# Linear attention in a fused two-layer kernel: row tiles for the products of keys and queries, two masked copies of q, and a new order of a chunk

### What is the reference?

```python
q = _feature_map(x @ wq + bq).reshape(b, t, H, D)      # H = 16, D = 16
k = _feature_map(x @ wk + bk).reshape(b, t, H, D)
v = (x @ wv + bv).reshape(b, t, H, D)
def step(carry, qkv):
    S, z = carry
    qt, kt, vt = qkv
    S = S + jnp.einsum('bhd,bhe->bhde', kt, vt)
    z = z + kt
    num = jnp.einsum('bhd,bhde->bhe', qt, S)
    den = jnp.einsum('bhd,bhd->bh', qt, z)[..., None] + EPS
    return ((S, z), num / den)
_, outT = jax.lax.scan(step, (S0, z0), (qT, kT, vT))
out = jnp.moveaxis(outT, 0, 1).reshape(b, t, e)
return out @ wo + bo
```

### What does the change do?

Each of the eight product matmuls of a chunk (four before) now contracts over 32 rows, two heads, in place of 128, and streams 256 columns: two copies of the queries, in which either the odd or the even heads are zero. Four such tiles lie one under the other in the array (`tile_position`), and each writes a PSUM bank of its own. ScalarE makes the two copies, by a scale per partition, where VectorE made a block of eight. The four strips of the output are formed together: first all four state matmuls, later all sixteen masked products. The step is reordered: the products of new come first, and both masks right after them on VectorE; k and v are copied by GpSimd under separate semaphores, k one chunk earlier.

```diff
--- before.py
+++ after.py
@@ -44,7 +44,7 @@
 _at = 0
 for _name, _width in (("ident", P), ("ones", P), ("before", P), ("upto", P), ("mask_q", P), ("mask_k", P),
                       ("iota", P), ("part", 1), ("headof", NE), ("blockdiag", NE * 17), ("tile_of", T * NE),
-                      ("expert", NE), ("expert_base", NE)):
+                      ("expert", NE), ("expert_base", NE), ("first_heads", 1), ("second_heads", 1)):
     CONSTS[_name] = (_at, _at + _width)
     _at += _width
 N_CONSTS = _at
@@ -72,6 +72,8 @@
     put("tile_of", np.repeat(np.arange(T), NE)[None, :])
     put("expert", np.arange(NE)[None, :])
     put("expert_base", np.arange(NE)[None, :] * CAP1)
+    put("first_heads", p // DH % 2 == 0)
+    put("second_heads", p // DH % 2 == 1)
     return c
 
 
@@ -1793,8 +1795,12 @@
         bias = s.sb("bias", [P, D], F32)
         kc = [s.sb(f"kc{i}", [P, HG, P], F32) for i in range(2)]
         vp = [s.sb(f"vp{i}", [P, H, 32], F32) for i in range(2)]
-        qblk = s.sb("qblk", [P, HG, NE, P], F32)
-        masked = [s.sb(f"masked{i}", [P, HG, NE, P], F32) for i in range(2)]
+
+        PAIR = 2
+        ROWS = PAIR * DH
+        TILES = P // ROWS
+        q_one = [s.sb(f"q_one{i}", [P, HG, PAIR, P], F32) for i in range(2)]
+        masked = [s.sb(f"masked{i}", [P, TILES, HG, PAIR, P], F32) for i in range(2)]
         k_tok = [s.sb(f"k_tok{i}", [P, HG, P], F32) for i in range(2)]
         state = s.sb("state", [P, HG, NE, 32], F32)
         outT = s.sb("outT", [P, G4, P], F32)
@@ -1803,17 +1809,17 @@
         oT = s.sb("oT", [P, DC, P], F32)
         y = s.sb("y", [P, D], F32)
         zeros = s.sb("zeros", [P, 2 * NE * 32], BF16)
-        ps_a = [s.ps(f"ps_a{i}", [P, NE, P]) for i in range(HG)]
+        ps_a = s.ps("ps_a", [P, TILES, HG, PAIR, P])
         ps_out = s.ps("ps_out", [P, G4, P])
         ps_s = s.ps("ps_s", [P, HG, NE, 32])
         ps_tok = s.ps("ps_tok", [P, H, 32])
 
         ps_o = ps_tok[:, 0:DC * P // 32].rearrange("p (k n) e -> p k (n e)", k=DC)
         ps_x = s.ps("ps_x", [P, 2, D])
-        names = ("w_in", "ready", "copied", "q_ok", "a_ok", "masked_ok", "k_turned", "k_ok", "out_ok", "outT_ok",
+        names = ("w_in", "ready", "k_copied", "v_copied", "q_ok", "a_ok", "masked_ok", "k_turned", "k_ok", "out_ok", "outT_ok",
                  "state_in", "state_ok", "turned", "den_ok", "o_ok", "o_turned", "oT_ok", "y_ok", "y_sum", "y_done",
                  "x_ok")
-        (w_in, ready, copied, q_ok, a_ok, masked_ok, k_turned, k_ok, out_ok, outT_ok, state_in, state_ok, turned,
+        (w_in, ready, k_copied, v_copied, q_ok, a_ok, masked_ok, k_turned, k_ok, out_ok, outT_ok, state_in, state_ok, turned,
          den_ok, o_ok, o_turned, oT_ok, y_ok, y_sum, y_done, x_ok) = (s.sem(n) for n in names)
         block = s.engines()
 
@@ -1848,13 +1854,13 @@
             pool.wait_ge(ready, 1)
 
             def step(b, old, now, new, newer, at):
+                if newer is not None:
+                    wait_apart(pool, k_turned, newer + 1, core.passed)
+                    pool.tensor_copy(kc[at][:], kT[:, :, ds(newer * P, P)]).then_inc(k_copied, 1)
                 if new is not None:
-                    other = 1 - at
-
                     wait_apart(pool, state_in, new + 1, core.passed)
-                    pool.tensor_copy(kc[other][:], kT[:, :, ds(new * P, P)])
-                    pool.tensor_copy(vp[other][:, :, 0:DH].rearrange("p (a h) e -> p a h e", a=1),
-                                     v[:, ds(new, 1), :].rearrange("p a (h e) -> p a h e", h=H)).then_inc(copied, 1)
+                    pool.tensor_copy(vp[1 - at][:, :, 0:DH].rearrange("p (a h) e -> p a h e", a=1),
+                                     v[:, ds(new, 1), :].rearrange("p a (h e) -> p a h e", h=H)).then_inc(v_copied, 1)
                 if old is not None:
                     wait_apart(pool, y_done, old + 1, core.passed)
                     pool.tensor_tensor(core.x[:, ds(old, 1), :], core.x[:, ds(old, 1), :],
@@ -1865,18 +1871,23 @@
         @block.scalar
         def _(act):
             def step(b, old, now, new, newer, at):
+                if newer is not None:
+                    act.wait_ge(a_ok, newer + 1)
+                    for n, heads in enumerate(("first_heads", "second_heads")):
+                        act.activation(q_one[at][:, :, n], qT[:, :, ds(newer * P, P)], ACT.Identity,
+                                       scale=core.c(heads)).then_inc(q_ok, 1)
+                if old is not None:
+
+                    act.wait_ge(y_ok, old + 1)
+                    act.wait_ge(o_turned, old + 1)
+                    act.activation(oT[:], ps_o, ACT.Copy).then_inc(oT_ok, 1)
                 if now is not None:
 
                     act.wait_ge(turned, now + 1)
                     act.wait_ge(out_ok, now + 1)
                     act.activation(outT[:], ps_out[:], ACT.Copy).then_inc(outT_ok, 1)
-                if old is not None:
-
-                    act.wait_ge(y_ok, old + 1)
-                    act.wait_ge(o_turned, old + 1)
-                    act.activation(oT[:], ps_o, ACT.Copy).then_inc(oT_ok, 1)
                 if new is not None:
-                    act.wait_ge(k_turned, new + 1)
+                    act.wait_ge(k_turned, new + 3)
                     act.activation(k_tok[1 - at][:], ps_x[:, 0].rearrange("p (g t) -> p g t", g=HG), ACT.Copy)\
                         .then_inc(k_ok, 1)
 
@@ -1888,6 +1899,7 @@
                 dve.memset(vp[i][:, :, DH:DH + 1], 1.0)
                 dve.memset(vp[i][:, :, DH + 1:], 0.0)
             dve.memset(zeros[:], 0.0).then_inc(ready, 1)
+            dve.sem_inc(masked_ok, 2)
             dve.wait_ge(w_in, 32)
 
             def first(b):
@@ -1897,18 +1909,18 @@
                 dve.memset(state[:], 0.0).then_inc(state_ok, 1)
 
             def step(b, old, now, new, newer, at):
-                def mask(hg):
-                    dve.wait_ge(a_ok, new * HG + hg + 1)
-                    dve.tensor_tensor(masked[1 - at][:, hg], ps_a[hg][:],
-                                      core.c("upto").unsqueeze(1).broadcast_to([P, NE, P]), ALU.mult)\
-                        .then_inc(masked_ok, 1)
-
+                if new is not None:
+                    dve.wait_ge(a_ok, new + 3)
+                    for half in range(2):
+                        tiles = slice(half * TILES // 2, (half + 1) * TILES // 2)
+                        dve.tensor_tensor(
+                            masked[1 - at][:, tiles].rearrange("p r g n t -> p (r g n) t"),
+                            ps_a[:, tiles].rearrange("p r g n t -> p (r g n) t"),
+                            core.c("upto").unsqueeze(1).broadcast_to([P, NE, P]), ALU.mult).then_inc(masked_ok, 1)
                 if now is not None:
                     dve.wait_ge(state_in, now + 3)
                     dve.tensor_tensor(state[:], ps_s[:], core.c("headof").unsqueeze(1).unsqueeze(3)
                                       .broadcast_to([P, HG, NE, 32]), ALU.mult).then_inc(state_ok, 1)
-                if new is not None:
-                    mask(0)
                 if old is not None:
                     dve.wait_ge(y_ok, old + 2)
 
@@ -1916,8 +1928,6 @@
                     dve.tensor_tensor(y[:], ps_x[:, 1], bias[:], ALU.add).then_inc(y_sum, 1)
                     dve.wait_ge(y_sum, old + 1)
                     dve.tensor_tensor(y[:], y[:], core.rows[:, 1, b, GATE_A], ALU.mult).then_inc(y_done, 1)
-                if new is not None:
-                    mask(1)
                 if now is not None:
                     dve.wait_ge(turned, now + 2)
                     dve.tensor_scalar(den[:], ps_tok[:, :, DH], DEN_EPS, None, ALU.add).then_inc(den_ok, 1)
@@ -1926,12 +1936,6 @@
                     dve.wait_ge(den_ok, now * 2 + 2)
                     dve.tensor_tensor(o[:], ps_tok[:, :, 0:DH], den[:].unsqueeze(2).broadcast_to([P, H, DH]),
                                       ALU.mult).then_inc(o_ok, 1)
-                if newer is not None:
-
-                    for hg in range(HG):
-                        dve.tensor_tensor(qblk[:, hg], qT[:, hg:hg + 1, ds(newer * P, P)].broadcast_to([P, NE, P]),
-                                          core.c("headof").unsqueeze(2).broadcast_to([P, NE, P]), ALU.mult)\
-                            .then_inc(q_ok, 1)
 
             run(dve, first, step)
 
@@ -1941,6 +1945,8 @@
             pe.sem_inc(state_in, 2)
             pe.sem_inc(turned, 1)
             pe.sem_inc(y_ok, 1)
+            pe.sem_inc(a_ok, 2)
+            pe.sem_inc(k_turned, 2)
             pe.wait_ge(ready, 1)
             pe.wait_ge(w_in, 32)
 
@@ -1951,27 +1957,38 @@
                           stop=False, skip_group_check=True)
 
             def step(b, old, now, new, newer, at):
-                def products(hg):
-                    pe.wait_ge(q_ok, new * HG + hg + 1)
-                    for n in range(2):
```

(58 more changed lines are left out.)

### Where does the old version spend its time?

How to read it: one execution, slowest core, us unless ns; L and a number is a source line. 1 busy time by engine, 2 the same in 40 slices (tenths; PEclk the granted TensorE clock), 3 DMA queues, 4 the chain that set the end, 5 groups by cost and what they waited for, 6 DMA issues and landing times. The chain is left out here.

```text
span 4079.1 us, 84288 instructions
## 1 busy us (share of the span) xinstructions
PE 3494.4 (86%) x27311; PEld 1870.2 (46%) x27311; DVE 2409.2 (59%) x5524; ACT 1599.8 (39%) x3266; POOL 1706.1 (42%) x1117
## 2 busy tenths in 40 slices
PE   6868999999999999999999967527999579895993
PEld 3322444444444444444444446524555345554562
DVE  3448777777777777777777347673111666666013
ACT  2322666666666666666666621101221321111110
POOL 1221665655656566656566644002443231110203
PEclk8987999999999999999999978557999789995997
DMA  4441111111111111111111031104332100001333
GB/s 156 145 141 41 35 42 43 35 46 42 34 46 36 41 42 35 47 36 41 44 35 46 11 119 65 43 0 119 78 80 52 43 15 0 1 0 50 115 113 93
DMA packets 229279, 224.88 MB, mean 55 GB/s; under 512 B 88722, under 2 KB 198547, under 8 KB 222739
## 3 DMA queue, kind: packets, MB, share of 16 engines
q1 hardware_dynamic: 213522, 194.33, 16.1%
q0 software_dynamic: 15360, 25.44, 3.2%
HBM read 138.58 MB, written 80.35 MB: 54 GB/s over the span
## 5 line engine op out<-in xcount | busy, mean ns | idle before, releaser
L635 POOL TENSOR_TENSOR attention_probs<-attention_probs 128x1024 f32<-128x1024 f32 (+2 forms) x640 | 1228.8, 1920 | 868.6 <-PE attention_ps_o L772 868.6
L665 ACT ACTIVATE attention_probs<-attention_ps_s 128x512 f32<-128x512 f32 (+3 forms) x2560 | 1197.7, 538 | 838.2 <-PE attention_ps_s L747 466.1
L695 DVE TENSOR_REDUCE attention_chunk_max<-attention_ps_m 128x1 f32<-128x512 f32 x1536 | 1005.5, 686 | 247.4 <-PE attention_ps_m L793 245.3
L793 PE MATMUL attention_ps_m<-attention_k_stack,attention_q_stack 96*128 96x512 bf16 (+3 forms) x2560 | 878.4, 358 | 43.2 <-DMA attention_v_head<-v_rows 33.9
L743 PE MATMUL attention_ps_s<-attention_q_stack,attention_k_stack 99*128 99x512 bf16 (+3 forms) x2560 | 798.5, 351 | 40.3 <-issue 27.2
L772 PE MATMUL attention_ps_o<-attention_probs,attention_v_head 128*32 128x256 f32 (+1 forms) x9728 | 640.5, 366 | 0.7 <-ACT attention_probs L665 0.4
L691 DVE CUSTOM_DVE_ANT_0 attention_ps_m<-attention_ps_m,attention_mask_wide 128x128 f32<-128x128 f32 (+3 forms) x1024 | 500.2, 498 | 219.3 <-PE attention_ps_m L793 201.7
L793 PEld LDWEIGHTS attention_ps_m<-attention_k_stack,attention_q_stack 96*128 96x128 bf16 x2560 | 243.6, 97 | 458.4 <-DVE attention_chunk_max L695 184.0
L783 PE MATMUL attention_ps_o<-attention_probs,consts 128*32 128x256 f32 (+1 forms) x5120 | 415.5, 360 | 0.4 <-POOL attention_probs L635 0.4
L772 PEld LDWEIGHTS attention_ps_o<-attention_probs,attention_v_head 128*32 128x32 f32 x9728 | 264.4, 109 | 273.6 <-issue 111.2
L743 PEld LDWEIGHTS attention_ps_s<-attention_q_stack,attention_k_stack 99*128 99x128 bf16 x2560 | 247.5, 98 | 306.1 <-ACT attention_probs L665 144.7
(11 more groups left out here) (278 smaller groups left out, 3935.2 us busy)
## 6 DMA issues: line engine op xcount, KB each, us to landing
qk_parts<-project_parts SPq DMA_DIRECT2D x64, 384.0 KB, 3.0
heads_out<-attention_results_sb SPq DMA_DIRECT2D x256, 64.0 KB
out_heads<-heads_out SPq DMA_DIRECT2D x8, 2048.0 KB, 7.9
experts_w<-in_f_w SPq DMA_DIRECT2D x16, 1024.0 KB, 8.4
attention_q_stack<-qk_parts SPq DMA_DIRECT2D x32, 384.0 KB
attention_k_stack<-qk_parts SPq DMA_DIRECT2D x32, 384.0 KB
experts_w<-in_e_w SPq DMA_DIRECT2D x24, 512.0 KB, 4.7
v_rows<-project_v SPq DMA_DIRECT2D x8, 1024.0 KB, 4.0
```

What stands on the lines that cost most here:

```text
L635: pool.tensor_tensor(probs[:, to, :, lo:], probs[:, to, :, lo:], probs[:, k % RING_P, :, lo:], ALU.add).then_inc(pair_ok, 1)
L665: act.activation(probs[:, k % RING_P, a, left(k):], ps_s[(2 * k + a) % RING_S][:, left(k):], ACT.Exp, scale=float(DH) ** -0.5).then_inc(pr ...
L695: last = dve.tensor_reduce(to, ps_m[m % RING_M][:, 0:w], AX.X, ALU.max)
L793: pe.matmul(ps_m[m % RING_M][:, 0:w], qs[at][0:STACK, a, jq * P:(jq + 1) * P], ks[at][0:STACK, a, c * GROUP:c * GROUP + w], start=True, st ...
```

### How long did it take before?

| | us |
|---|---|
| median of 3 runs | 4081.42 |
| lowest, highest | 4077.68, 4083.18 |
| profiled execution, its own time | 4081.09 |
| span of the profiled execution | 4079.1 |
| TensorE busy | 3494.4 (86%) |
| VectorE busy | 2409.2 (59%) |
| GpSimd busy | 1706.1 (42%) |
| ScalarE busy | 1599.8 (39%) |

### What happened to the run time?

Change in run time: -2.9%.

| | before | after |
|---|---|---|
| median of 4 runs, us | 4082.3 | 3962.93 |
| lowest, highest, us | 4077.68, 4083.81 | 3955.77, 3973.35 |
| ratio, 95% interval | | 0.971 (0.9693 to 0.9727) |
| span of the profiled execution, us | 4079.1 | 3954.0 |

The change saves 119 us, 2.9%. In the two traces the linear stage runs from the load of its bias to the last addition to x: from 3328.8 to 3678.9 us before, from 3325.8 to 3553.8 us after, 350.1 and 228.0 us. Of the 125 us between the spans 122 lie there; the other 3 are a later start of the stage in the trace of before.

A forecast was written before the change was run, and what follows sets the result against it. TensorE was taken to bound the linear stage; 1.9 + 0.8 + 0.86 - 0.3 = 3.3 us a chunk over about 30 of 32 chunks gave 4081 - 100 = 3981 us, between 3950 and 4030, with 94% for faster.

The forecast's parts named there:

- products that are only serial: Linear stage products: the less favourable case of row tiles running serially with weight loads hidden, kernel about 4035 us.
- That TensorE bounds the stage: Steady linear stage: TensorE sets the pace, busy 91% at a granted clock of 1.00, VectorE 67%.
- The products, forecast at 1.5 us a chunk: Key-query products: four row tiles overlap, 3.44 us a chunk becomes 1.5 us (1.1 to 1.9), saving 1.9 us.
- a factor of 2.5: Overlap expected of row tiles, from eight column-tile records advancing by 0.35 us where serial would be 0.86 us.
- The strips, forecast to save 0.8 us a chunk: Output: state matmuls 0.86 us, strips 1.2 us, switches 0.2 us; 2.3 us instead of 3.1 us.
- The wait of 0.86 us for the masks: TensorE's wait in each chunk: 0.86 us goes because masks are made a step ahead.
- The terms against: Each chunk: 0.3 us added for the switch into row tiles and a wait on y before the turn of k.
- VectorE's relief: Query blocks, 2.35 us a chunk, leave VectorE for two short ScalarE copies; VectorE is off the path.
- the 4.5 us that VectorE has left in a chunk: VectorE's remaining work a chunk: 10.24 x 0.67 - 2.35 = 4.5 us, off the path.
- The sum: Linear stage: 1.9 + 0.8 + 0.86 - 0.3 = 3.3 us saved a chunk, 100 us over about 30 chunks.
- the two TensorE terms: Savings on TensorE a chunk: 1.9 us from the products and 0.8 us from state matmuls and strips.

### Why was the prediction right, and where its steps missed?

**The main cause.** The kernel went from 4082.3 to 3962.9 us because TensorE, which sets the pace of the linear stage, streams the products of keys and queries in four row tiles at once: 1.08 us a chunk in place of 3.44 us. With the same matmuls over the full array the kernel took 4030.6 us (the forecast had about 4035 us for products that are only serial), so the tiles carry some 71 of the 119 us, by the ratios. Joining the four strips of the output carries 38 us (3997.2 us with them undone). These two are the gain; the new order is worth 9 us at most. The parts need not add up to the whole, since each was undone with the others in place.

**That TensorE bounds the stage: right.** It was busy 91% of a steady stretch before and is 97% after, at a granted clock of 1.00 both times. So what was saved on TensorE was saved in the end.

**The products, forecast at 1.5 us a chunk: mechanism right, size too cautious.** They took 1.08 us, 3.3 times faster than the 3.55 us that the same sixteen records took over the full array. The forecast leaned on a factor of 2.5, read off eight column-tile records that stood between full-array matmuls, and added weight loads. That factor had changes of the tile shape in it: eight such records between full-array matmuls advanced by 0.35 us, thirty-two in a row took 1.01 us in the changed kernel, 0.25 us for eight. And nothing had to be added for weight loads: the sixteen of the products span 0.75 us and lie under the products' 1.08 us. With all tiles in one row group the overlap went, and the products took 3.64 us. The Trainium skill, "TensorE: Matmul & The Clock Gate", Part 3, says that matmuls overlap when they lie in distinct row groups, and gives 3.07 times for four tiles of 32 rows and 512 columns. These runs agree, with 3.3 times at 256 columns.

**The strips, forecast to save 0.8 us a chunk: right, somewhat low.** State matmuls and strips together took 0.99 + 1.01 = 2.0 us, against 3.1 us before, and with the alternation put back they took 3.0 us. The forecast had 0.86 us for the state matmuls, 0.2 us for the switches and 1.2 us for the strips; no row gave that last figure, and it is the one that was too high. The Trainium skill, "TensorEngine Tiling (Array Packing)", Tiling Modes, Key Properties, says that a change of the tiling mode drains TensorE. The trace agrees in that the queue of weight loads sits idle for 0.17 to 0.33 us at each such change in the changed kernel (0.46 us ahead of the products in every second chunk), and not between full-array matmuls with different operands. The new chunk has four such changes where the old one had eight, with 0.12 to 0.20 us each.

**The wait of 0.86 us for the masks, said to go because masks are made a step ahead: it went, but the reason given was too simple.** With the old order put back, and short products in one piece and joined strips kept, no wait for a mask returned: the second mask ended 0.17 us before it was needed. The products end earlier, and all four state matmuls run while the mask is being made. What the old order brings is another wait, of 0.62 us, ahead of the turn of k (the transposition of the keys), for the sum y (output times wo, plus the bias) that VectorE makes; during it the mask is finished. With the old order the kernel took 3970.5 us, by the ratios 9 us more than with the new one.

**The terms against, a switch into row tiles and a wait for the sum y, forecast at 0.3 us: too low.** They came to 0.54 us: the turn of o takes 0.1 us more, with a switch behind it, the turn of k 0.3 us more on average, with the switch into row tiles behind it and in every second chunk an idle stretch of 0.23 us, and the turn of now 0.14 us more, with the short wait for y behind it.

**VectorE's relief, given no term: right, but only half the question.** With a chunk of 10.24 us VectorE was busy 67% of the time, and nothing in the trace waits for the query block that it built. With the chunk at 6.46 us it would cost: with that work put back (2.66 us a chunk in this run, 2.35 us in the kernel before) and nothing waiting for it, VectorE was busy 98.5% of the time, the chunk took 7.07 us and the kernel 3984.7 us, 21 us more by the ratios. The forecast counted the 4.5 us that VectorE has left in a chunk and found them off the path, which is right (72% of 6.46 us, or 4.65 us, in the trace). It did not ask whether the full work would have stayed off the path of the shorter chunk, and there it does not.

**The sum.** 3.3 us a chunk were forecast and 10.24 - 6.46 = 3.8 us came: 2.36 from the products, 1.10 from the strips, 0.86 from the wait, less 0.54. The forecast took this over 30 chunks, since fill and drain would gain less. In the traces the 26 steady chunk intervals of the two sequences save 97.5 us, 3.7 us each in the first and 3.8 us in the second, and fill and drain gain more than their share: 7.4 us at the start of the stage, where the first y follows the load of the bias after 21.4 us in place of 28.8 us, 9.6 us between the sequences (19.6 us from y to y in place of 29.2 us) and 7.6 us in the last chunks of both, 122 us together. The forecast of 3981 us had every part, with the two TensorE terms under-sized by 0.8 us together and the terms against by 0.2 us; that it came within 18 us is in part that these two errors point opposite ways.

**Left open.** How the 119 us split between parts that help each other was not measured beyond undoing one part at a time. Whether the row tiles would overlap as well if they wrote one PSUM bank was not tried. The time that the old order costs is within the intervals of the two ratios; its wait is seen in the trace.

### What carries over to other kernels?

When a contraction is short and padded with zeros, give each 32 rows a row group of their own (and, as was done here, a PSUM bank) and issue them in rotation: here the same columns then streamed 3.3 times as fast, and not at all faster when all lay in one row group. Gather matmuls of one tile shape together: four changes of shape in a chunk in place of ten brought 1.0 us here. When the bounding engine gets faster by a third, recount the work of the next one: what was off the path may bound the new one, and moving it away is then part of the gain.

### What did the runs show that was not expected?

**The clock falls behind narrow serial matmuls, in most chunks.** With all 32-row tiles in one row group, TensorE was busy without a break, and in the chunk that was looked at the granted clock still went from 1.00 in the products to 0.54 and 0.59 in the matmuls behind them, the lower of the two levels, 1.2 GHz, for most of it. The kernel took 4107.2 us, some 75 us more than with full-array products, although the products themselves were only 0.09 us a chunk longer. With full-array products of the same number and columns, and with the four groups in rotation, the granted clock stayed at 1.00. What TensorE had done before it fell was one product after another on 32 of its 128 rows. Of the 26 steady chunks four took 8.8 us, with a granted clock of 1.00 from end to end; the others took 10.4 to 12.5 us. What decides which chunks are spared is open.

**Every second chunk is 0.4 us longer.** The chunk takes 6.27 and 6.66 us by turns in the change, and the longer one has an idle stretch of 0.23 us ("issue") ahead of the products. The loop holds two chunks and runs six times for a sequence, so it returns five times, and in each sequence exactly five chunks are long; the two full chunks behind its last round, whose code is written out, take 6.27 or 6.28 us one after another. So the long ones go with the return of the loop, with only a short turn of k queued ahead of it; in the old order, where the turn of now (0.6 us) ends the step, all chunks take 6.82 us. No run without the loop was made. It is how the new order loses 0.2 us a chunk of the 0.6 us that it gains.

**VectorE and GpSimd slow each other.** With the work of the old query block put back on VectorE, GpSimd's copies of k that lay under it took three times as long, and the block's two writes themselves took 2.66 us in place of 2.35 us. The groups of instructions, the run with the block work first and the change second:

```profile
L1860 POOL COPY linear_kc<-linear_kT 128x256 f32 x12 | 15.8, 1316 | 9.0 <-PE linear_ps_x L2024 9.0
```

```profile
L1859 POOL COPY linear_kc<-linear_kT 128x256 f32 x12 | 4.8, 397 | 8.2 <-PE linear_ps_x L2016 8.2
```

In the steady chunks GpSimd was busy 48% of the time and TensorE never waited for it; the 0.3 us on VectorE, the busiest engine there, are part of what that run lost. Between the two sequences it did cost: GpSimd's addition to x took 2.01 us in place of 0.72 us, the first copy of k stood behind it, and TensorE waited for that copy. From y to y this stretch took 22.5 us in place of 19.6 us.
